# Mixture of experts: routed rows read by a transposing DMA instead of being transposed on TensorE

## The diff under test

The row's first 128 words are read by `dma_start_transpose`, as 256 fp16 values, straight into `xgT`; a second DMA of 8 bytes for each of 128 rows reads number and weight into `tags`. The transposes, both copies, `xg` and their semaphores are gone. A fetch into a buffer now waits until the first layer of four tiles before has been computed (`r_up`), where it waited for the copies of that tile; the readers of `tags` wait for the small DMA.

```diff
@@ -148,7 +148,7 @@
         wgt = sb("wgt", [P, 2, NT])
         hs, yT = sb("hs", [P, 4, H]), sb("yT", [P, GT * P])
         sh = sb("sh", [P, GT, D])
-        xg, xgT = sb("xg", [P, UNROLL, ROW], I32), sb("xgT", [P, UNROLL, 2, P], F16)
+        xgT = sb("xgT", [P, UNROLL, 2, P], F16)
         tags, to_row = sb("tags", [P, ENTRIES, 2], I32), sb("to_row", [P, UNROLL], I32)
 
         yg = pq[:].rearrange("p s k t -> p (s k t)")[:, 0:UNROLL * D].rearrange("p (n d) -> p n d", n=UNROLL)
@@ -165,7 +165,6 @@
         sharedU, sharedY = [psU0, psU1], [psY, psA]
 
         routedU = [psU0, psU1, psT1, psV]
-        routedT = [b[:].bitcast(F16) for b in (psT2, psA)]
         routedY = [psY, psG]
 
         s_first, s_wm, s_par, s_cst, s_small = (sem(n) for n in ("s_first", "s_wm", "s_par", "s_cst", "s_small"))
@@ -195,10 +194,10 @@
         dif_done, dif_exp, wgt_done = sem("dif_done"), sem("dif_exp"), sem("wgt_done")
         s_sent, s_zero = sem("s_sent"), sem("s_zero")
         s_xg = [sem(f"s_xg{n}") for n in range(UNROLL)]
+        s_tag = [sem(f"s_tag{n}") for n in range(UNROLL)]
         s_yg = [sem(f"s_yg{n}") for n in range(UNROLL)]
-        r_turned, r_num, r_xgT, r_up, r_act, r_down, r_y, r_row, r_seen, r_first, r_bias, r_second = (
-            sem(n) for n in ("r_turned", "r_num", "r_xgT", "r_up", "r_act", "r_down", "r_y", "r_row", "r_seen",
-                             "r_first", "r_bias", "r_second"))
+        r_up, r_act, r_down, r_y, r_row, r_seen, r_first, r_bias, r_second = (
+            sem(n) for n in ("r_up", "r_act", "r_down", "r_y", "r_row", "r_seen", "r_first", "r_bias", "r_second"))
         fin_last = sem("fin_last")
         s_back = [sem(f"s_back{n}") for n in range(len(PIECES))]
         mixed_done, fin_done, s_out = sem("mixed_done"), sem("fin_done"), sem("s_out")
@@ -308,8 +307,10 @@
                     return
                 n = k % UNROLL
                 if from_tile(t, k, UNROLL):
-                    sp.wait_ge(r_num, t + (k + 1 - UNROLL))
-                sp.dma_start(xg[:, n, :], rows_dram[bass.ds(first_rows[k], P), :]).then_inc(s_xg[n], 16)
+                    sp.wait_ge(r_up, t + (k + 1 - UNROLL))
+                    sp.wait_ge(s_tag[n], uses(t, k))
+                sp.dma_start_transpose(xgT[:, n, :, :], rows_dram[bass.ds(first_rows[k], P), 0:D].bitcast(F16)).then_inc(s_xg[n], 16)
+                sp.dma_start(tags[:, bass.ds(t + k, 1), :], rows_dram[bass.ds(first_rows[k], P), NUMBER:WEIGHT + 1]).then_inc(s_tag[n], 16)
 
             tile_steps(sp, fetch, lambda t: load(mybir.EngineType.SP, tile_i[0:1, bass.ds(t, UNROLL)], UNROLL, NE * RG))
             bv = back_dram.rearrange("(i p k) d -> p i k d", p=P, k=TOPK)
@@ -446,7 +447,7 @@
                 n = k % UNROLL
                 if from_tile(t, k, UNROLL):
                     pool.wait_ge(s_yg[n], uses(t, k))
-                pool.wait_ge(r_num, t + (k + 1))
+                pool.wait_ge(s_tag[n], uses(t, k) + 16)
                 g.tensor_copy(to_row[:, n:n + 1], tags[:, bass.ds(t + k, 1), 0]).then_inc(r_row, 1)
 
             def send_back(t, k):
@@ -592,7 +593,7 @@
                 act.wait_ge(r_down, t + (k + 1))
                 if from_tile(t, k, UNROLL):
                     act.wait_ge(s_yg[n], uses(t, k))
-                act.wait_ge(r_num, t + (k + 1))
+                act.wait_ge(s_tag[n], uses(t, k) + 16)
                 s.activation(yg[:, n, :], routedY[n % 2][:, 0:D], ACT.Copy, 
                              scale=tags[:].bitcast(F32)[:, bass.ds(t + k, 1), 1]).then_inc(r_y, 1)
 
@@ -932,15 +933,6 @@
             dve.wait_ge(wlo_done, NE)
             dve.wait_ge(b2_done, 1)
 
-            def copy_turned(t, k):
-                n = k % UNROLL
-                dve.wait_ge(r_turned, t + (k + 1))
-                if from_tile(t, k, UNROLL):
-                    dve.wait_ge(r_up, t + (k + 1 - UNROLL))
-                v.tensor_copy(xgT[:, n, :, :], routedT[n % 2][:, 0:2 * P].rearrange("p (k t) -> p k t", k=2)).then_inc(r_xgT, 1)
-
-                v.tensor_copy(tags[:, bass.ds(t + k, 1), :], xg[:, n, NUMBER:WEIGHT + 1]).then_inc(r_num, 1)
-
             def take_first(t, k, e):
                 n = k % UNROLL
                 if from_tile(t, k, 2):
@@ -961,7 +953,6 @@
 
                 if inside(t, k + 1):
                     take_first(t, k + 1, experts[k + 2])
-                    copy_turned(t, k + 1)
                 if isinstance(t, int) and t + k == 0:
                     shared_base(len(JOBS) - 2)
                 if inside(t, k - 1):
@@ -971,7 +962,6 @@
                 return load(mybir.EngineType.DVE, expert_i[0:1, bass.ds(t, UNROLL + 2)], UNROLL + 2, NE - 1)
 
             take_first(0, 0, experts_from(0)[1])
-            copy_turned(0, 0)
             tile_steps(dve, routed, experts_from)
 
 
@@ -1156,18 +1146,9 @@
                 unit(u, 0, BEFORE)
 
 
-            def turn_rows(t, k):
+            def first_layer(t, k):
                 n = k % UNROLL
                 pe.wait_ge(s_xg[n], uses(t, k) + 16)
-                if from_tile(t, k, 2):
-                    pe.wait_ge(r_xgT, t + (k - 1))
-                for half in range(2):
-                    last = tr(routedT[n % 2][:, P * half:P * half + P], xg[:].bitcast(F16)[:, n, D * half:D * half + D], ident16[:])
-                last.then_inc(r_turned, 1)
-
-            def first_layer(t, k):
-                n = k % UNROLL
-                pe.wait_ge(r_xgT, t + (k + 1))
                 pe.wait_ge(r_first, t + (k + 1))
                 if isinstance(t, int) and t + k == 2:
                     pe.wait_ge(base_done, len(JOBS) - 1)
@@ -1196,14 +1177,11 @@
 
             def routed(t, k, _):
 
-                if inside(t, k + 1):
-                    turn_rows(t, k + 1)
                 if inside(t, k):
                     first_layer(t, k)
                 if inside(t, k - 2):
                     second_layer(t, k - 2)
 
-            turn_rows(0, 0)
             shared_back(len(JOBS) - 2)
             tile_steps(pe, routed)
 
```

## The program it belongs to

```python
...
        gates = xf @ rW + rb
        topk_vals, topk_idx = jax.lax.top_k(gates, TOP_K)
        topk_probs = jax.nn.softmax(topk_vals, axis=-1)
        onehot = topk_idx[:, :, None] == jnp.arange(NUM_EXPERTS)[None, None, :]
        w = jnp.sum(topk_probs[:, :, None] * onehot, axis=1)
        h = _gelu(jnp.einsum('td,edh->eth', xf, W1) + b1[:, None, :])
        y = jnp.einsum('eth,ehd->etd', h, W2) + b2[:, None, :]
        moe = jnp.einsum('te,etd->td', w, y)
...
```

## The kernel as it stood

| what | value |
|---|---|
| measured, median of 3 runs | 222.17 us (221.07 to 225.22) |
| span of the profiled execution | 219.0 us |
| TensorE matmul (PE) | 168.0 us busy, 77% |
| VectorE (DVE) | 146.1 us busy, 67% |
| GpSimd (POOL) | 124.4 us busy, 57% |
| ScalarE (ACT) | 112.5 us busy, 51% |
| transfers of the HWDGE queue q1 | 19680 packets, 15.81 MB, 23.8% of 16 engines |
| fetches `xg<-expert_rows` | 39, 65.0 KB each, 1.8 us from issue to landing |

### Profiler output for the unedited kernel

How to read it: one execution, slowest core, us unless ns; L and a number is a source line. 1 busy time by engine, 2 the same in 40 slices (tenths; PEclk the granted TensorE clock), 3 DMA queues, 4 the chain that set the end, 5 groups by cost and what they waited for, 6 DMA issues and landing times.

```text
span 219.0 us, 5102 instructions
## 1 busy us (share of the span) xinstructions
PE 168.0 (77%) x1347; PEld 122.7 (56%) x1347; DVE 146.1 (67%) x603; ACT 112.5 (51%) x297; POOL 124.4 (57%) x169
## 2 busy tenths in 40 slices
PE   0542736677589999999408999999999999998700
PEld 0211634554254555444208999999999999984300
DVE  2999999999985635994306765666666667530392
ACT  2280533567335643545102777777777777765200
POOL 3435268665568867787730266566556556664250
PEclk9999995589979999999955999999999999999965
DMA  6939990010022210123113222222222222000863
GB/s 198 348 95 290 371 366 31 24 30 24 1 63 73 73 50 27 49 64 108 61 40 69 51 70 62 60 68 60 60 72 48 63 61 60 26 26 12 279 196 96
DMA packets 22409, 20.97 MB, mean 96 GB/s; under 512 B 3039, under 2 KB 17635, under 8 KB 22395
## 3 DMA queue, kind: packets, MB, share of 16 engines
q1 hardware_dynamic: 19680, 15.81, 23.8%
q0 software_dynamic: 2272, 4.24, 5.9%
q10 hardware_dynamic: 442, 0.76, 1.0%
HBM read 13.85 MB, written 6.35 MB: 92 GB/s over the span
## 4 chain that ended last, share of the span: by engine, by line
PE 42%; POOL 21%; issue 13%; DVE 13%; DMA 7%; SPq 1%; ACT 0%; DVEq 0%; POOLq 0%
POOL expert_rows L404 12%; PE psY L1194 10%; PE psG L1194 9%; POOL gd L369 3%; DMA w_raw<-expert_results 3%; PE psU L1181 2%; PE psU L1179 2%; PE psU L1180 2%; PE psY L1091 2%; POOL rstd L375 2%; POOL rows L380 2%; DVE stats L650 1%; PE psY L1191 1%; PE psG L1191 1%; DMA fst<-in_first 1%
## 5 line engine op out<-in xcount | busy, mean ns | idle before, releaser
L457 POOL DMA_INDIRECT expert_results<-pq,to_row x39 | 39.5, 1014 | 34.3 <-DVE tags L942 13.8
L404 POOL DMA_INDIRECT expert_rows<-rows,pos x32 | 34.4, 1074 | 10.5 <-issue 8.5
L525 ACT ACTIVATE hs<-psU,par 128x512 f32<-128x512 f32 x32 | 21.8, 687 | 22.8 <-PE psU L1079 22.8
L586 ACT ACTIVATE hs<-psU,b_now 128x128 f32<-128x128 f32 x80 | 22.8, 368 | 16.4 <-PE psU L1181 16.4
L948 DVE COPY gs<-w1hl 128x1024 f16 x39 | 17.6, 450 | 9.9 <-issue 9.9
L1194 PE MATMUL psY<-gd,hs 128*128 128x128 f32 x160 | 23.2, 288 | 0.0
L1091 PE MATMUL psY<-hs,w_raw 128*128 128x512 f32 x42 | 22.0, 614 | 0.0
L1194 PE MATMUL psG<-gd,hs 128*128 128x128 f32 x152 | 22.0, 288 | 0.0
L1194 PEld LDWEIGHTS psY<-gd,hs 128*128 128x128 f32 x160 | 19.4, 191 | 1.3
L1194 PEld LDWEIGHTS psG<-gd,hs 128*128 128x128 f32 x152 | 18.4, 191 | 1.3
L940 DVE COPY xgT<-psT 128x256 f16<-128x256 f16 x20 | 5.8, 291 | 17.8 <-PE psT L1165 17.8
(11 more groups left out here) (210 smaller groups left out, 464.9 us busy)
## 6 DMA issues: line engine op xcount, KB each, us to landing
w_raw<-in_w SPq DMA_DIRECT2D x20, 256.0 KB, 6.8
xg<-expert_rows SPq DMA_DIRECT2D x39, 65.0 KB, 1.8
mtab<-modulation SPq DMA_DIRECT2D x8, 256.0 KB, 5.8
x_sb<-in_x SPq DMA_DIRECT2D x4, 256.0 KB, 5.5
rows<-rows SPq DMA_DIRECT2D x8, 128.0 KB, 2.2
w_raw<-expert_results SPq DMA_DIRECT2D x4, 256.0 KB, 4.9
w_raw<-expert_results SPq DMA_DIRECT2D x2, 512.0 KB, 5.2
expert_results<-pq,to_row POOLq DMA_INDIRECT x39, 2.2
```

Of the source, the lines that this page charges most:

```text
L404: g.indirect_dma_start(rows_dram, bass.IndirectOffsetOnAxis(ap=pos[:, n:n + 1], axis=0), rows[:, i, k, :], None).then_inc(s_sent, 16)
L457: g.indirect_dma_start(back_dram, bass.IndirectOffsetOnAxis(ap=to_row[:, n:n + 1], axis=0), yg[:, n, :], None, bounds_check=T * TOPK - 1, ...
L525: s.activation(hs[:, u % 4, :], sharedU[u % 2][:], ACT.Gelu, bias=p_("b1")[:, r:r + 1], scale=1.0 / WSCALE).then_inc(act_done, 1)
L586: last = s.activation(hs[:, n, ch * P:ch * P + P], routedU[n][:, ch * P:ch * P + P], ACT.Gelu, bias=b1_now[:, n, ch:ch + 1], scale=1.0 / W ...
```

## Forecast, written ahead of the run

The prediction took TensorE to bound the routed stage. If reads keep pace, 222.2 less 4.3 for the transposes plus 0.5 gives 218.4 us, with a range of 215 to 242 us.

## Measured

Run time went up by 4.1%.

The kernel after took 231.08 us (median of 4 runs, 230.04 to 231.29), beside 222.81 us of the kernel before (221.07 to 225.22): 1.0414 times as long, with a 95% interval of 1.0366 to 1.0463, where the medians differ by 8.3 us. The ratio is taken over fast runs alone and leaves out the 225.22 us. 218.4 us were forecast.

A forecast was written before the change was run, and what follows sets the result against it.

The forecast's parts named there:

- TensorE sets the pace of the routed stage: Routed stage, 150 to 160 us: TensorE busy 10.00 of 10.00 us, other engines less; a tile lasts about 2.03 us.
- two transposes fewer are worth 0.11 to 0.17 us a tile, 4.3 to 6.6 us: Routed stage: two transposes leave TensorE, two slots of 0.055 us at least, 0.17 us at most, over 39 tiles.
- at the start the change comes out even or costs 1 us: First tile: transposes and copy leave, 0.73 us; the transposing read was expected to land at least that much later.
- queue and transfer together must stay under about 1.9 us a tile: Fetches of the routed stage: their rate matters, so SyncE's queue and transfer together must stay under about 1.9 us a tile.
- The new wait, for the first layer four tiles earlier: Fetches wait for the first layer four tiles earlier; some 7 us to land, enough for several times the latency before.
- 1.5 us of queue time a tile are left for the transposing read: SyncE's queue: beside a second read as long as a plain one (0.333 us), 1.5 us remain, over four times the plain one.
- The way to the slower side: Transposing read holds queue or DMA engines longer, say 2.4 us a tile altogether: about 238 us; slower by over 2% given 0.38.

## Looking back

### Why the prediction was wrong

**The main cause.** The kernel became 8.3 us slower (231.08 against 222.81 us) because SyncE's queue, which issues both reads of a tile, needs 2.245 us for one tile, where TensorE had needed 2.026. The difference of 0.22 us times 38 distances is 8.3 us. With the small read left out the kernel took 216.97 us, with the transposing read made a plain one 216.21 us, and with the small read issued twice 250.76 us.

**That TensorE sets the pace of the routed stage: right for the kernel before.** Its chain has one tile every 2.026 us there. In the kernel after TensorE is busy only 9.00 of 10 us between 150 and 160 us, and holds 2% of the chain.

**That two transposes fewer are worth 0.11 to 0.17 us a tile, 4.3 to 6.6 us: right, at the low end.** In the two kernels in which the queue has slack, the one without the small read and the one with a plain read, the tiles follow each other by 1.915 us, 0.11 us less than before, or 4.2 us over 38 distances. From the issue of the first read to the start of the last second layer the stage took 82.8 us before, 78.8 us without the small read and 77.2 us with the plain one. As a whole the two kernels were 5.5 and 6.2 us faster than the kernel before.

**That at the start the change comes out even or costs 1 us: right where TensorE sets the pace.** Without the small read the stage was 4.0 us shorter, where the pace alone gives 4.2 us, so the start came out about even. With the plain read it was 5.6 us shorter: there the start gained 1.4 us. The transposing reads gave that back; the chain shows one of them, the fourth, landing 4.17 us after its issue. In the kernel after, the first layer of the first tile starts at 116.95 us and started at 116.93 us, but that of the fourth tile starts at 125.94 us, where it was 122.30. TensorE waited 2.17 us, until 122.46 us, for the third tile's read, issued at 118.38 us, and the granted clock between 120 and 130 us averages 0.67 in place of 0.97. The chain runs over SyncE's queue there all the same, so these 3.6 us add nothing to the 8.3.

**That queue and transfer together must stay under about 1.9 us a tile: right as far as the queue goes.** It took 2.245 us a tile in the kernel after, and the kernel was slower; where it had slack, the tiles came at 1.915 us. The new wait, for the first layer four tiles earlier, was no matter either: in the kernel after the queue never sits in it.

**That 1.5 us of queue time a tile are left for the transposing read: this is the step that failed.** The sum took a tile's time on the queue to be the lengths of the two DMA instructions, 1.9 less 0.33 and, rounded down, 1.5. The transposing read was 1.17 us, well inside the 1.5 allowed, and the small one 0.39. What was left out is 0.68 us a tile of work around them: address arithmetic and issue ahead of each DMA, and 0.98 us once in four tiles for the loop and the loading of row numbers. 1.18 + 0.38 + 0.68 = 2.24 us. By these figures an estimate of the true allowance for the transposing read is 1.92 - 0.38 - 0.68 = 0.86 us.

The trace of the kernel before could have told this. The waits of SyncE's queue in its routed stage (in us in total, times, longest us):

```profile
SPq L312 <- DVE tags L942: 43.7, 35, 1.9
```

It waited 1.25 us a tile, so of the 2.026 us its own work took an estimated 0.78 us, with a DMA instruction of 0.333 us in it. The other 0.44 us were there to be counted before a second DMA was added.

**The way to the slower side was named, with the wrong condition.** It was said to need a transposing read longer than 1.5 us on the queue or the DMA engines, and was put at 2.4 us a tile and 238 us. It came with one of 1.17 us, at 2.245 us a tile and 231 us. Nothing shows the DMA engines in it: their share was 0.25 between 150 and 160 us, and 0.24 before.

The Trainium skill, in "DMA: Bandwidth & Descriptors" under "Issuing engines are not separate DMA queues", says that issuing DMAs from several engines saves only the sequencer's time, and that this is usually small beside the DMA. This case is an exception to the second half: of 2.4 us from issue to landing the transposing read held the queue for 1.17 us, and queue time was the bound. To issue the small read from another engine would follow from the first half; it wasn't tried, so what it brings is not shown.

### What to carry to other kernels

When work moves from a compute engine to a DMA, count the issuing engine as an engine: its time for one tile is the distance from one issue to the next when nothing is waited for, with address arithmetic, loop and register loads in it, and not the length of the DMA instruction (here 2.245 us a tile against 1.18 + 0.38 us of instructions). Compare that with the pace of the bound engine before the change, and count every DMA that the change splits off, however few bytes it has. How much room a queue has is what it waits in the profile before (here 1.25 us a tile), and not its idle time between DMA instructions.

### What the runs showed of the hardware that was not expected

- A transposing read of 128 rows of 512 bytes held SyncE's queue for 1.167 us, a plain one of the same bytes 0.340 us: 3.4 times as long. Half the bytes still took 1.099 us.
- In the median its landing was less dear: 2.4 us from issue against 1.8 us, so that the 0.83 us more on the queue are more than the whole difference. Single ones at the start of the stage landed after about 4 us, where no plain read took over 2.3 us. The Trainium skill, in "Advanced Engine Details and Errata" under "X-Bar Transpose (TRN2)", calls transposing DMAs as fast as regular ones. The medians do not speak against it for the transfer, the late landings leave it open, and for the issue the measured 1.167 against 0.340 us decides otherwise.
- A read of 8 bytes in each of 128 rows took as much of the queue as one of 512 bytes (0.342 against 0.340 us where both were plain), and with what lies around it cost 0.54 us a tile beside the transposing read.
